# Causal mask of the own keys: from a mask matmul in each score bank to VectorE's fused add-and-maximum

### Which function is being tuned?

```python
scale = 1 / sqrt(8)
att  = einsum('bhqd,bhkd->bhqk', q, k) * scale         # own keys, 256 x 256 a head
att  = where(tril(ones((T, T))), att, -inf)
y    = softmax(att) @ v
attc = einsum('bhqd,bhkd->bhqk', qc, kc) * scale       # context keys, 256 x 1601 a head
y    = y + softmax(attc) @ vc
x    = x + tanh(g_xattn) * (y @ Wp + bp)               # x was layer-normed ahead of the projections
x    = x + tanh(g_ffn) * top2_of_8_experts(layernorm(x))
```

### Which lines change?

The mask matmul is taken out of the own units. The two score matmuls open and close their banks themselves. VectorE runs, for each of the two heads, one `tensor_tensor_reduce` that adds a float32 mask from SBUF to the scores, writes the sum back in place to PSUM, and takes the maximum, in place of one `tensor_reduce` over both heads. `own_mask` is a [128, 256] tile: zeros in its first half, the triangle in its second; for the first 128 queries its second half is read, for the others all of it. GpSimd sets it with a memset and a select where it built the bf16 mask before.

```diff
+        own_mask = sb("own_mask", [P, T])
...
                     if u == NU - GROUP:
                         pe.wait_ge(first_own_in, 3 * DMA)
                         pe.wait_ge(spread_done, 1)
-                        pe.wait_ge(mask_set, 1)
...
                     both = out.rearrange("p (h n) -> p h n", n=T)
-                    pe.matmul(both[:, :, own], ident_b[:, :], mask_q[:, :].unsqueeze(1).broadcast_to([P, 2, P]),
-                              start=True, stop=False, skip_group_check=True)
                     for h in range(2):
                         mm = pe.matmul(both[:, h, 0:(qt + 1) * P], q_n[:, i + h, SELF, own], kx[:, g, 0:(qt + 1) * P],
-                                       start=False, stop=(h == 1), skip_group_check=True)
+                                       start=True, stop=True)
                 mm.then_inc(unit_ready, 1)
...
+                if kind != "cross" and n == 0 and u == NU - GROUP:
+                    dve.wait_ge(mask_set, 2)
                 src = ps_a[:, RING_PLACE["unit", n, u] % BANKS, :]
                 if kind == "cross":
                     out, src = max_x[:, i, qt, kc:kc + 1], src[:, 0:QW if kc < QUARTERS - 1 else LAST_W]
+                    nc.vector.tensor_reduce(out, src, AX_X, ALU.max).then_inc(unit_reduced, 1)
                 else:
-                    out, src = max_s[:, i:i + 2, qt], src.rearrange("p (h n) -> p h n", n=T)[:, :, 0:(qt + 1) * P]
-                nc.vector.tensor_reduce(out, src, AX_X, ALU.max).then_inc(unit_reduced, 1)
+                    both, allowed = src.rearrange("p (h n) -> p h n", n=T), own_mask[:, T - (qt + 1) * P:T]
+                    for h in range(2):
+                        a = nc.vector.tensor_tensor_reduce(both[:, h, 0:(qt + 1) * P], both[:, h, 0:(qt + 1) * P], allowed, 1.0, LOWEST,
+                                                           ALU.add, ALU.max, max_s[:, i + h, qt:qt + 1])
+                    a.then_inc(unit_reduced, 1)
...
-            nc.gpsimd.affine_select(out=mask_q[:, :], in_=mask_q[:, :], compare_op=ALU.is_ge, fill=NEG, base=0,
+            nc.gpsimd.memset(own_mask[:, :], 0.0).then_inc(mask_set, 1)
+            pool.wait_ge(mask_set, 1)
+            nc.gpsimd.affine_select(out=own_mask[:, P:T], in_=own_mask[:, P:T], compare_op=ALU.is_ge, fill=NEG, base=0,
                                     pattern=[[-1, P]], channel_multiplier=1).then_inc(mask_set, 1)
```

More of the change, by code:

```diff
@@ L27 @@
 NEG = -1.0e37
+LOWEST = -3.0e38
 DMA = 16
```

### What did one profiled run look like?

One profiled execution on the slowest core, in us unless ns is written; L12 is line 12 of the kernel. 1 busy time (PEld: TensorE's weight loads), 2 busy tenths in 40 slices (PEclk: granted clock), 3 DMA queues, 4 the chain that ended last, 5 costly groups with the idle time before them and its releaser, 6 DMA issues.

```text
span 293.1 us, 5331 instructions; the slowest of 8 cores (291.2 to 293.1 us)
## 1 busy us (share of the span) xinstructions
PE 276.9 (94%) x2015; PEld 183.8 (63%) x2015; DVE 211.0 (72%) x474; ACT 185.7 (63%) x366; POOL 118.2 (40%) x128
## 2 busy tenths in 40 slices
PE   8969989999999999999999998999799789999993
PEld 2465856556666666665666665566355479888872
DVE  6369988897797888788879888878210174746995
ACT  1345317666666765775865665677588848988880
POOL 5286940745801751661490392140150160001551
PEclk9999999999999999999999999999989989999998
DMA  4276859203004203301500600200220000054001
GB/s 122 49 153 130 197 108 178 73 0 110 2 0 143 65 2 103 104 0 28 181 2 1 202 4 0 83 0 2 63 64 29 0 2 1 2 118 171 3 0 36
DMA packets 8692, 18.55 MB, mean 63 GB/s; under 512 B 1743, under 2 KB 4528, under 8 KB 8666
## 3 DMA queue, kind: packets, MB, share of 16 engines
q1 hardware_dynamic: 8666, 18.21, 24.2%
HBM read 11.07 MB, written 2.18 MB: 45 GB/s over the span
## 4 chain that ended last, share of the span: by engine, by line
PE 83%; DVE 7%; ACT 3%; DMA 2%; issue 2%; SPq 1%; POOL 0%; DVEq 0%; ACTq 0%; POOLq 0%
PE ps_a L529 19%; PE ps_y L564 16%; PE ps_s L492 14%; PE ps_m L492 3%; PE ps_m L727 3%; PE ps_a L660 3%; PE ps_a L661 2%; PE ps_a L664 2%; DVE kx L1093 2%; PE ps_a L537 2%; PE ps_a L534 2%; PE ps_s L693 2%; DMA kx<-k_parts 2%; PE ps_s L690 1%; PE ps_s L691 1%
## 5 line engine op out<-in xcount | busy, mean ns | idle before, releaser
L1021 DVE TENSOR_REDUCE max_x<-ps_a 128x1 f32<-128x400 f32 (+1 forms) x256 | 128.8, 567 | 17.3 <-PE ps_a L529 16.7
L856 ACT ACTIVATE probs<-ps_s 128x512 f32<-128x512 f32 x180 | 96.3, 605 | 59.5 <-PE ps_s L492 59.4
L529 PE MATMUL ps_a<-kx,q 128*128 128x400 f32 (+1 forms) x256 | 94.3, 379 | 3.4 <-DMA kx<-k_parts 2.2
L492 PE MATMUL ps_s<-q,kx 128*128 128x512 f32 x180 | 72.3, 410 | 0.9 <-DMA q<-shift_t 0.9
L529 PEld LDWEIGHTS ps_a<-kx,q 128*128 128x128 f32 x256 | 47.9, 188 | 25.8 <-DVE max_x L1021 13.4
L1327 POOL TENSOR_SCALAR q<-q_rows,head_mask 128x512 fp32r<-128x512 f32 (+1 forms) x32 | 46.9, 1483 | 36.3 <-DMA q_rows<-q_parts 36.3
L564 PE MATMUL ps_y<-probs,v 128*9 128x256 f32 (+1 forms) x832 | 55.4, 380 | 1.5 <-POOL probs L1338 1.5
L1338 POOL TENSOR_SCALAR_AFFINE_SELECT probs<-probs 128x512 f32<-128x512 f32 x16 | 10.2, 637 | 75.3 <-ACT probs L856 75.2
L492 PEld LDWEIGHTS ps_s<-q,kx 128*128 128x128 f32 x180 | 33.7, 191 | 10.4 <-ACT probs L856 3.9
L564 PEld LDWEIGHTS ps_y<-probs,v 128*9 128x9 f32 (+1 forms) x832 | 17.2, 89 | 23.9 <-issue 5.3
L856 ACT ACTIVATE probs<-ps_m 128x512 f32<-128x512 f32 x44 | 27.4, 622 | 1.0 <-PE ps_m L492 1.0
(11 more groups left out here) (177 smaller groups left out, 375.6 us busy)
## 6 DMA issues: line engine op xcount, KB each, us to landing
ctx_in<-in_ffn_w SPq DMA_DIRECT2D x8, 512.0 KB, 4.1
kx<-k_rows SPq DMA_DIRECT2D x12, 232.1 KB, 3.2
kx<-k_parts SPq DMA_DIRECT2D x9, 232.1 KB, 4.7
k_rows<-probs SPq DMA_DIRECT2D x3, 512.0 KB, 7.3
q_rows<-q_parts SPq DMA_DIRECT2D x21, 64.0 KB, 2.5
q<-gate_rows SPq DMA_DIRECT2D x2, 512.0 KB, 6.6
probs<-gate_rows SPq DMA_DIRECT2D x2, 512.0 KB, 8.5
ctx_in<-in_ctx_t SPq DMA_DIRECT2D x2, 406.5 KB
```

Of the source, the lines that this page charges most:

```text
L492: pe.matmul(out, chunk, rows, start=True, stop=True).then_inc(scores_ready, 1)
L529: mm = pe.matmul(out[:, 0:width], q_n[:, i, CROSS, qt * P:(qt + 1) * P], kx[:, g, k0:k0 + width], start=True, stop=True)
L856: act.activation(out, score_banks[score_bank(number)].rearrange("p (i n) -> p i n", n=width), ACT.Exp, scale=SCALE).then_inc(exp_done, 1)
L1021: nc.vector.tensor_reduce(out, src, AX_X, ALU.max).then_inc(unit_reduced, 1)
```

### What were the times without the change?

| | |
|---|---|
| time, median of 3 runs | 295.05 us (294.85 to 295.14) |
| time of the profiled execution | 294.83 us |
| its span on the slowest core | 293.1 us (all cores 291.2 to 293.1) |
| mean granted TensorE clock of that core | 0.984 |
| busy: TensorE, VectorE, ScalarE, GpSimd | 276.9, 211.0, 185.7, 118.2 us |
| mask matmuls, own-key score matmuls of the units | 32, 64 |
| cross and own maxima on VectorE | 256 and 32 instructions, 135.3 and 17.6 us |

### What happened to the run time?

Slower: a run takes 0.90% more time than it did.

| | before | after |
|---|---|---|
| time, median of 5 runs each | 294.85 us | 297.16 us (296.68 to 298.75) |
| time of the profiled execution | 294.83 us | 298.75 us |
| its span on the slowest core | 293.1 us | 297.0 us |
| spans of all cores | 291.2 to 293.1 us | 291.9 to 297.0 us |
| busy: TensorE, VectorE | 276.9, 211.0 us | 279.5, 214.6 us |

The ratio of after to before is 1.0090, with a 95% interval of 1.0057 to 1.0124: the kernel is slower, by 2.65 us (1.7 to 3.7) as the ratio has it and by 2.3 us as the two medians have it. The ratios and the averages of spans leave out executions in the chip's slower state, in which the cores of one die show a lower granted clock.

The account below looks back on a forecast made before the run. TensorE was taken to bound all head groups after the first, VectorE the first. Seven groups lose 1.5 or gain about 2.3 us, the first adds 0.6 to 1.9 less tenths; forecast 1.2 us slower, 296.2 us, range 293.4 to 299.5.

Parts of the forecast that it names:

- two terms of the sum: Seven later groups: TensorE stalls of 0.70 us against mask-matmul savings of 0.48 us a group, 7 x (0.70 - 0.48) = 1.5 us.
- What the mask matmul gives back: In 28 own-unit score banks of the TensorE-bound stretch, about 0.12 us goes with each mask matmul: 3.3 us, all on the path.
- What the dearer maxima cost: VectorE's fused maxima on 256-column banks: 0.16 us more a bank without a read-out, 0.48 us with one.
- The stalls: At a group's first and last 256-column banks, TensorE held about 0.35 us each with a read-out, under 0.1 without.
- The first group: VectorE is the bound there; its four banks add 0.6 to 1.9 us, less some tenths from a shorter TensorE queue.
- The rival: The fused maximum costs nothing extra, VectorE's slack absorbs it, kernel ends at 293.6 us; chance of faster 0.28.

### Why the prediction came close, and where its terms were off

The change makes the kernel 0.90% slower (0.57 to 1.24%), 2.65 us. Forecast were 1.2 us slower, 296.2 us in a range of 293.4 to 299.5; measured were 297.16 us. The direction and the place of the loss held, the size forecast was at most half of the measured one, and that the time came out this near is in part luck: two terms of the sum were too large by nearly the same amount and cancelled, and one effect was missing. The 1.2 us themselves were set between two sums, about 3 us slower if the maximum needs a read-out and about 1.5 us faster if not.

The main cause is VectorE, whose dearer maxima hold TensorE up in two steps of each group. With the mask matmuls kept and only the maxima fused, the kernel took 297.23 us, ratio 1.0075 (1.0051 to 1.0100), as slow as the whole change within the intervals. With the mask matmuls taken out and the old maxima kept it took 294.24 us, 0.8 us (0.1 to 1.5) less than before. In the loop over the seven later groups the first is 1.85 us longer than before and the second 0.55 us shorter.

**What the mask matmul gives back.** The prediction took 0.12 us for each of 28 banks, 3.3 us, "all on the path". This is the step that failed. That loop (first score matmul to last cross unit, 159.95 us before) got 0.55 us shorter by it, not 3.3. Three of the four own units of a group follow the probability-value matmuls, and there the mask matmul had stood in front of a float32 weight load that nothing else covers: from the unit's first weight load to the next score matmul it is 0.36 us with the mask matmul and 0.34 us without, where the old maxima are kept. A weight load takes 0.19 us for the float32 scores; for the bf16 identity it was 0.10 us. The Trainium skill (TensorE: Matmul & The Clock Gate, "Weight-path perf modes — Fast Weight Load (FWL) and DoubleRow") has the fast load only for types other than FP32, and the two durations agree. The fourth unit follows a 512-column matmul that covers the load; that step did shrink by the full 0.12 us, 3.20 to 3.08. But the step behind it waits for VectorE's shift and grew by as much, 3.42 to 3.55 us with the old maxima. So a share of 256 columns in a bank was read as time of the path, and it wasn't: as the timelines have it, the 0.35 us were set by the weight loads.

**What the dearer maxima cost.** The prediction had 0.16 us a bank without a read-out and 0.48 us with one, and held the read-out the likelier. It exists, 64 times 141 ns, but it starts together with the next operation. On VectorE's queue a 256-column own unit takes 0.13 us longer (0.74 against 0.61 us to the next maximum), nearly the price without a read-out. The stalls were rightly placed: in the step of the first 256-column unit and in that behind the shift. With the VectorE half alone these two grew by 0.13 and 0.19 us, not by 0.35 each. Stalls of 4.9 us less savings of 3.4 us were forecast for the loop, +1.5 us; measured were 1.85 us and 0.55 us, and +1.4 us for both together. Both terms were wrong and their difference was right.

**The first group.** Forecast were 0.6 to 1.9 us on VectorE's path less some tenths. On the path it is 0.3 us: 3.40 us in place of 3.09 from the first own maximum to the transpose of the shift. What the prediction did not have is that TensorE, with less work and a later release, now idles 2.01 us at that point where it idled 1.29; with the mask matmuls alone gone it was 1.40 us, with the fused maxima alone 1.64 us. In the profiled executions of the two kernels with the 2.01 us, the whole change and the change in the first group only, its clock then fell to 1.2 GHz for about 3 us on 3 of 16 cores, and the first scores came 4.7 us after the transpose in place of 3.2. In those of the kernel before and of five variants, with idle times of 0.71 to 1.64 us, it did so there on none of 48 cores. The metric is the slowest core, and in both executions it was such a core. With six warming matmuls put into that wait the loss fell from 0.90% to 0.39% (0.21 to 0.56%), though a third of that difference, 0.5 us, is device time outside the slowest core's span, which this wait doesn't explain. With the change in the first group alone the kernel took 295.57 us, ratio 1.0032 (1.0010 to 1.0054). The two halves by themselves, in whose profiled executions no clock fell at this point, make 1.4 us together (+2.2 and -0.8 us), about what the loop loses; the rest of the 2.65 us, as far as the intervals carry it, is put down to this stretch and to the time outside the spans.

**The rival.** "The read-out costs nothing extra, and the kernel ends faster at 293.6 us" was half true: the read-out is nearly free, and still nothing was to be gained, as the mask matmuls' 3.3 us weren't there.

**What stays open.** The warmed kernel and the change were each compared with the kernel before, not with each other, and how often the fall comes is known from a few profiled executions only. What the 0.5 us between the slowest core's span and the device time are, and why only the change and the kernel with the old maxima and no mask matmul have them, isn't shown. Nor is it shown what decides on the clock's falls behind the loop: between 235 and 245 us there was one on 21 of 24 cores in the three kernels whose 256-column units of the later groups are as before, and on 20 of 40 in the other five. Such falls make up to 1.9 us between the cores of one execution, so a difference under 1 us between two of these kernels is better read from the loop than from the whole time. That the uncovered weight loads, and nothing else, hide the mask matmul is argued from the timelines of the kernels with and without it; no kernel changed the weight loads alone.

### What carries over to other kernels?

A small matmul is worth what its absence shortens, not its columns: look whether it runs where the next weight load would stand bare, and whether the step behind waits for another engine. Moving work off an engine that is "99% busy" to one that is 83% busy loses when, in a few steps of each group, the second is the one that is waited for; find these steps and take the price there. And where the end of one stage is a chain on another engine, count what the change does to TensorE's idle time at that point, since the slowest of eight cores pays if its clock falls.

### What did the runs show of the hardware that had not been expected?

- The fused add-and-maximum takes 316 ns on 128 and 448 ns on 256 columns (PSUM and SBUF in, PSUM out), and the read-out of its result 141 ns; back to back, the pairs follow each other every 0.25 and 0.38 us, as the read-out and the next fused operation start at the same time. One plain maximum over both heads in the same order took 0.44 and 0.65 us.
- After 2.01 us of idle time between busy stretches TensorE's clock fell to 1.2 GHz on 3 of 16 cores; after 1.64 us, in the kernel with the fused maxima and the mask matmuls, on none of 8.
- The clock also falls between 21 and 29 us on single cores, behind TensorE's wait for the first keys, in the kernel before as well (1 of 8 cores); so it doesn't need the change.
- Behind the loop the clock falls again, between 236 and 243 us, on all eight cores of the kernel before. From the last cross unit to the end a core without a fall there took 87.0 to 87.4 us, one with a single fall 87.0 to 88.6 us, and one on which the clock was low twice or for twice as long 88.5 to 89.1 us.
